# Output stage and routing of a state-space and mixture-of-experts layer, run as one pipeline over blocks of 512 tokens

**Trace summary.** How to read it: one execution, slowest core, us unless ns; L and a number is a source line. 1 busy time by engine, 2 the same in 40 slices (tenths; PEclk the granted TensorE clock), 3 DMA queues, 4 the chain that set the end, 5 groups by cost and what they waited for, 6 DMA issues and landing times. The chain is left out here.

```text
span 1938.9 us, 34132 instructions
## 1 busy us (share of the span) xinstructions
PE 1830.7 (94%) x11718; PEld 1614.7 (83%) x11718; DVE 1466.9 (76%) x2462; ACT 1132.0 (58%) x2013; POOL 1387.3 (72%) x1862
## 2 busy tenths in 40 slices
PE   5879999999999999999999999997965999999997
PEld 5867888888888888888888888886964788888886
DVE  7877887887888787888788888775564677777874
ACT  5966666666666666666666666664432433333442
POOL 4877888888788888888888888884442565656663
PEclk9989999999999999999999999999987999999998
DMA  5455345234333334334424333324655221222100
GB/s 165 172 171 132 76 92 111 63 89 100 74 89 94 80 77 97 89 76 99 89 66 108 78 74 89 74 54 116 199 193 173 72 66 50 61 54 59 60 22 22
DMA packets 139519, 180.43 MB, mean 93 GB/s; under 512 B 44609, under 2 KB 84833, under 8 KB 139361
## 3 DMA queue, kind: packets, MB, share of 16 engines
q1 hardware_dynamic: 139360, 178.42, 35.3%
HBM read 135.62 MB, written 42.76 MB: 92 GB/s over the span
## 5 line engine op out<-in xcount | busy, mean ns | idle before, releaser
L437 POOL TENSOR_SCALAR hd_dec<-hd_cum,hd_cumT 128x256 f32<-128x256 f32 (+1 forms) x1024 | 419.9, 428 | 187.7 <-DVE hd_ps_dt L939 184.9
L443 POOL TENSOR_TENSOR hd_dec<-hd_dec,hd_mask 128x512 f32<-128x512 f32 x256 | 330.7, 1292 | 21.3
L781 ACT ACTIVATE hd_m_h<-hd_ps_v 128x384 fp32r<-128x384 f32 x256 | 125.8, 491 | 338.0 <-DVE hd_ps_v L939 338.0
L552 PE MATMUL hd_ps_v<-hd_bc 128*128 128x128 f32 (+1 forms) x1536 | 283.2, 261 | 2.2 <-DVE hd_m_l L947 2.2
L929 DVE TENSOR_TENSOR hd_bc<-hd_ps_v,hd_bc 128x512 fp32r<-128x512 f32 x256 | 176.8, 691 | 140.0 <-ACT hd_bc L768 140.0
L552 PE MATMUL hd_ps_dt<-hd_bc 128*128 128x128 f32 (+1 forms) x1536 | 282.5, 261 | 0.0
L552 PEld LDWEIGHTS hd_ps_v<-hd_bc 128*128 128x128 f32 x1536 | 248.7, 189 | 13.3 <-issue 3.4
L1723 POOL TENSOR_TENSOR ffn_ch_f<-ffn_ch_f,ffn_wbc 128x512 f32<-128x512 f32 (+1 forms) x96 | 160.1, 1671 | 138.5 <-DVE ffn_ch_f L1792 131.7
L569 PE MATMUL hd_ps_v<-hd_m_h,hd_vp 128*64 128x256 f32 (+1 forms) x1024 | 256.7, 251 | 1.5 <-DVE hd_m_l L947 1.5
L552 PEld LDWEIGHTS hd_ps_dt<-hd_bc 128*128 128x128 f32 x1536 | 246.1, 189 | 0.0
L567 PE MATMUL hd_ps_v<-hd_m_l,hd_vp 128*32 128x256 f32 (+1 forms) x1024 | 234.6, 251 | 0.0
(11 more groups left out here) (262 smaller groups left out, 4784.1 us busy)
## 6 DMA issues: line engine op xcount, KB each, us to landing
hd_cum<-cum_scratch SPq DMA_DIRECT2D x64, 1024.0 KB, 8.8
hd_w_raw<-w_bc SPq DMA_DIRECT2D x32, 256.0 KB, 7.7
vT_scratch<-hd_vs SPq DMA_DIRECT2D x16, 512.0 KB, 2.9
val_scratch<-hd_vtok SPq DMA_DIRECT2D x16, 512.0 KB, 2.7
hd_vst<-val_scratch SPq DMA_DIRECT2D x128, 64.0 KB, 8.2
hd_vT<-vT_scratch SPq DMA_DIRECT2D x64, 128.0 KB, 6.6
y_scratch<-hd_yst SPq DMA_DIRECT2D x128, 64.0 KB, 2.6
out_yb<-y_scratch SPq DMA_DIRECT2D x64, 128.0 KB, 2.8
```

The costliest lines, as they stand in the source:

```text
L437: last = pool.tensor_scalar(dec[t % 3][:, s, c * SEQ:c * SEQ + w], cum[k][:, j, s * SEQ + c * P:(s + 1) * SEQ], ncumT[:, tile, g * GH + j: ...
L443: pool.tensor_tensor(tri, tri, mask[:].unsqueeze(1).unsqueeze(1).broadcast_to([P, 2, 2, P]), ALU.add).then_inc(msk_done, 1)
L552: return pe.matmul(ps_c[s][:, c * SEQ:c * SEQ + SEQ - c * P], bc[t % 2][:, keys, 0, own], bc[t % 2][:, queries, 1, seen], start=c == 1 and ...
```

**Starting point.**

| what | value |
|---|---|
| time, median of 3 runs | 1939.19 us (1935.36 to 1939.84) |
| profiled execution, its own time | 1940.7 us |
| its span in the profile | 1938.9 us |
| TensorE (PE) busy | 1830.7 us, 94% |
| VectorE (DVE) busy | 1466.9 us, 76% |
| GpSimd (POOL) busy | 1387.3 us, 72% |
| ScalarE (ACT) busy | 1132.0 us, 58% |
| granted TensorE clock, mean | 0.977 |

**Computes.**

```python
# 16 sequences x 256 tokens = 4096 tokens, DM = 256, DI = 512, E = 8 experts, 2 chosen, HID = 704
x = x + mixer(layernorm(x))            # heads: Y per head; then (Y * silu(gate)) @ W_out.T
h = layernorm(x)
logits = h @ gate_w.T                  # per token, 8 logits
topw, sel = top_k(logits, 2)
topw = softmax(topw, axis=1)           # over the 256 tokens of a sequence, for each of the two ranks
base_up, base_gate = h @ w_up.T, h @ w_gate.T
for e in range(8):                     # low-rank part of rank 16 for each expert
    c = sum(where(sel == e, topw, 0))
    h_e = silu(base_up + 2*h@up_A[e].T@up_B[e].T) * (base_gate + 2*h@gate_A[e].T@gate_B[e].T)
    mixed += c*h_e;  lora += 2*(c*h_e)@down_A[e].T@down_B[e].T
out = x + mixed @ w_down.T + lora
```

**Change tried.**

`stage_mixer_out` and `stage_route` become one stage, `stage_back`, of 11 unrolled steps. Step s holds the gate product of block s, the output product and residual of block s-1, the normalising and transposing of block s-2, and the logits of block s-3. Moments are finished for each block. The expert weights are loaded and split in steps 1 to 8, into columns of `xh` and `xl` that the gate product has read. The gate product has two PSUM banks where it had four. The routing is in two parts: blocks 0 and 1 in `stage_back`, blocks 2 to 7 in the first four steps of the experts. Block 0 of the normalised input, its masks and weights stay in SBUF. The helper passes in `Routing` are those of before, on fewer columns.

```diff
+class Routing:
+    PARTS = ((0, 2), (2, NBLK))
...
-def stage_mixer_out(nc, d, keep):
-def stage_route(nc, d, keep, expert_weights):
+def stage_back(nc, d, keep, expert_items, routing):
+        LOADS = {1: (("au", "ag", "wu"), out_w, 1), 2: (("bu", "bg"), route_w, 1), 4: (("wg",), expert_w, 2),
+                 5: (("da", "db"), expert_w, 5), 6: (("wd",), expert_w, 6)}
+        SPLITS = {3: ("bu", "bg"), 4: ("au", "ag", "wu"), 5: ("wg",), 7: ("da", "wd"), 8: ("db",)}
+        ps_g = [sc.bank(f"ps_g{k}") for k in range(2)]
...
+        @block.tensor
+            for s in range(LASTSTEP):
+                if live(s):
+                    gate(s)
+                if s == 6:
+                    pe.wait_ge(lg_done, 3)
+                    routing.turn(pe, 0, top_at, hot_at)
+                if s < NBLK and live(s - 3):
+                    logits(s - 3)
+                if live(s - 1):
+                    project_out(s - 1)
+                if s >= NBLK:
+                    logits(s - 3)
+                if live(s - 3):
+                    turn_logits(s - 3)
+                if live(s - 2):
+                    turn(s - 2)
...
+        @block.scalar
+            for s in range(LASTSTEP):
+                if live(s):
+                    for ct in range(CT):
+                        act.wait_ge(g_done, CT * s + ct + 1)
+                        at_least(act, u_done, CT * (s - 1) + ct + 1)
+                        act.activation(sg[ct][:], ps_g[ct % 2][:], ACT.Silu).then_inc(sg_done, 1)
+                if s == 0:
+                    out_w.split_hi(act, "out")
+                if live(s - 2):
+                    act.wait_ge(var_ready, s - 1)
+                    act.activation(rstd[s % 2][:], rstd[s % 2][:], ACT.Sqrt).then_inc(root_done, 1)
+                if live(s - 3):
+                    act.wait_ge(l_done, s - 2)
+                    at_least(act, lt_done, s - 3)
+                    act.activation(lgT[:], ps_l[:], ACT.Copy).then_inc(lT_done, 1)
+                if live(s):
+                    at_least(act, o_done, 2 * (s - 1))
+                    for ct in range(CT):
+                        act.wait_ge(u_done, CT * s + ct + 1)
+                        act.activation(u_h[s % 2][:, ct, :], yb[s % 2][:, ct, :], ACT.Copy).then_inc(uh_done, 1)
...             # weight splits and soften(0), then x2h of block s-2, high part of the normalised input
+        @block.vector
+            for s in range(LASTSTEP):
...             # x2l of block s-3, the low part
+                if live(s):
+                    low(s, 0)
+                    low(s, 1)
+                if live(s - 2):
+                    normalise(s - 2)
+                if live(s):
+                    low(s, 2)
+                    low(s, 3)
...
+                if live(s - 1):
+                    residual(s - 1)
...             # lg of block s-3
+                if s in (4, 5):
+                    v.wait_ge(lg_done, 2)
+                    routing.find(v, 0, s - 4)
...
 def stage_experts(nc, d, w, keep, routing):
+                if isinstance(c, int) and c == 1:
+                    routing.turn(pe, 1, top_at, hot_at)
...
+                if isinstance(c, int) and c == 2:
+                    routing.soften(act, 1, top_at, hot_at)
...
+                if isinstance(c, int) and c == 0:
+                    routing.find(v, 1, 1)
+                if isinstance(c, int) and c == 1:
+                    routing.highest(v, 1, top_at)
+                if isinstance(c, int) and c == 2:
+                    routing.share(v, 1)
-            v.wait_ge(msk_in[0], 32)
             masked_ax(0, 0, (0, 1))
+            routing.find(v, 1, 0)
             walk(v, step)
```

More of the change, by code:

```diff
@@ new lines, with __init__, tile, groups @@
+class Routing:
+    PARTS = ((0, 2), (2, NBLK))
+    def __init__(self, sc, place):
+        at = 0
+        def tile(rows, *shape):
+            nonlocal at
+            size = math.prod(shape)
+            made, at = place[0:rows, at:at + size], at + size
+            if len(shape) == 1:
+                return made
+            names = "abcd"[:len(shape)]
+            return made.rearrange(f"p ({' '.join(names)}) -> p {' '.join(names)}", **dict(zip(names, shape)))
+        most = max((b - a) * TPB for a, b in self.PARTS)
+        self.ident = tile(P, P)
+        self.lg = tile(P, TILES, E)
+        self.hot = tile(P, TILES, 2, E)
+        self.hotT = tile(P, 4, P)
+        self.cand = tile(P, most, E)
+        self.best_of = tile(P, TILES)
+        self.rank = tile(P, E)
+        self.top = [tile(P, CPS, 2, 2 * (b - a)) for a, b in self.PARTS]
+        soft = tile(4 * max(b - a for a, b in self.PARTS), SEQ)
+        self.soft = [soft[0:4 * (b - a), :] for a, b in self.PARTS]
+        self.mx, self.tot, self.inv = ([tile(4 * (b - a), 1) for a, b in self.PARTS] for _ in range(3))
+        assert at <= 4 * BLK
+        self.small_in, self.step, self.top_done, self.hot_done, self.topT_done, self.hotT_done = (
+            sc.sem(n) for n in ("small_in", "step", "top_done", "hot_done", "topT_done", "hotT_done"))
+        self.mx_step, self.mx_done, self.soft_exp, self.inv_done, self.soft_done, self.hot_copied, self.out = (
+            sc.sem(n) for n in ("mx_step", "mx_done", "soft_exp", "inv_done", "soft_done", "hot_copied", "out"))
+    def groups(self, p):
+        a, b = self.PARTS[p]
+        return range(a // 2, b // 2)
+    def find(self, v, p, r):
+        a, b = self.PARTS[p]
+        on = slice(a * TPB, b * TPB)
+        tiles = (b - a) * TPB
+        wide = [P, tiles, E]
+        best, lg, cand, step = self.best_of[:, on], self.lg[:, on, :], self.cand[:, 0:tiles, :], self.step
+        done = 9 * p + 5 * r
+        if r == 1:
+            v.scalar_tensor_tensor(lg, self.hot[:, on, 0, :], -3.0e38, lg, ALU.mult, ALU.add).then_inc(step, 1)
+            v.wait_ge(step, done)
+        v.tensor_reduce(best, lg, AX_X, ALU.max).then_inc(step, 1)
+        v.wait_ge(step, done + 1)
+        v.tensor_copy(self.top[p][:, :, r, :].rearrange("p c s -> p s c"), best.rearrange("p (s c) -> p s c", c=CPS)
+                      ).then_inc(self.top_done, 1)
+        v.tensor_tensor(cand, lg, best.unsqueeze(2).broadcast_to(wide), ALU.is_equal).then_inc(step, 1)
+        v.wait_ge(step, done + 2)
+        v.tensor_tensor(cand, cand, self.rank.unsqueeze(1).broadcast_to(wide), ALU.mult).then_inc(step, 1)
+        v.wait_ge(step, done + 3)
+        v.wait_ge(self.top_done, 2 * p + r + 1)
+        v.tensor_reduce(best, cand, AX_X, ALU.max).then_inc(step, 1)
+        v.wait_ge(step, done + 4)
+        v.tensor_tensor(self.hot[:, on, r, :], cand, best.unsqueeze(2).broadcast_to(wide), ALU.is_equal
+                        ).then_inc(self.hot_done, 1)
+        v.wait_ge(self.hot_done, 2 * p + r + 1)
+    def turn(self, pe, p, top_at, hot_at):
+        pe.wait_ge(self.top_done, 2 * (p + 1))
+        for c in range(CPS):
+            last = pe.transpose(top_at[:, c * P:(c + 1) * P], self.top[p][:, c, :, :].rearrange("p r s -> p (r s)"),
+                                self.ident)
+        last.then_inc(self.topT_done, 1)
+        pe.wait_ge(self.hot_done, 2 * (p + 1))
+        for i, g in enumerate(self.groups(p)):
+            last = pe.transpose(hot_at[:, i * P:(i + 1) * P],
+                                self.hot[:, g * 8:(g + 1) * 8, :, :].rearrange("p t r e -> p (t r e)"), self.ident)
+        last.then_inc(self.hotT_done, 1)
+    def highest(self, v, p, top_at):
+        v.wait_ge(self.topT_done, p + 1)
+        v.tensor_reduce(self.mx[p], top_at, AX_X, ALU.max).then_inc(self.mx_step, 1)
+        v.wait_ge(self.mx_step, p + 1)
+        v.tensor_scalar(self.mx[p], self.mx[p], -1.0, None, ALU.mult).then_inc(self.mx_done, 1)
+    def soften(self, act, p, top_at, hot_at):
+        act.wait_ge(self.mx_done, p + 1)
+        act.activation(self.soft[p], top_at, ACT.Exp, bias=self.mx[p], accum_out=self.tot[p]).then_inc(self.soft_exp, 1)
+        act.wait_ge(self.hotT_done, p + 1)
+        g = self.groups(p)
+        act.activation(self.hotT[:, g[0]:g[-1] + 1, :].rearrange("p b l -> p (b l)"), hot_at, ACT.Copy
+                       ).then_inc(self.hot_copied, 1)
+    def share(self, v, p):
+        v.wait_ge(self.soft_exp, p + 1)
+        v.reciprocal(self.inv[p], self.tot[p]).then_inc(self.inv_done, 1)
+        v.wait_ge(self.inv_done, p + 1)
+        v.tensor_scalar(self.soft[p], self.soft[p], self.inv[p], None, ALU.mult).then_inc(self.soft_done, 1)
+    def store(self, sp, d, p):
+        a, b = self.PARTS[p]
+        seqs = 2 * (b - a)
+        sp.wait_ge(self.hot_copied, p + 1)
+        for g in self.groups(p):
+            sp.dma_start(d["hot"][:, g * 8 * P:(g + 1) * 8 * P].rearrange("q (t l) -> t q l", t=8),
+                         self.hotT[:, g, :]).then_inc(self.out, 16)
+        sp.wait_ge(self.soft_done, p + 1)
+        for r in range(2):
+            sp.dma_start(d["soft"][r:r + 1, 2 * a * SEQ:2 * b * SEQ].rearrange("o (s l) -> (o s) l", l=SEQ),
```

(269 more changed lines are left out.)

331 lines of the change are left out of this document (69 added, 262 removed).

**Forecast.** The prediction took the kernel to be bound first by TensorE, then by latency. Its terms, 48 - 14 - 7 - 3 + 3 = 27, rounded to 28 us saved, gave 1911 us, range 1893 to 1928.

**Effect.** The kernel needs nearly the same time, 0.24% less.

The changed kernel takes 1933.83 us (median of 17 runs, 1926.82 to 1938.02) where the kernel before takes 1938.33 us (17 runs, 1934.24 to 1940.55): a ratio of 0.9976, 95% interval 0.9966 to 0.9986. It is faster by 4.5 us, not by the 28 us forecast; 1933.83 lies above the range of 1893 to 1928. The profiled execution took 1933.49 us (span 1931.7 us, mean granted clock 0.98); that of the kernel before took 1940.7 us, 2.4 above its median, so differences between the two traces come out a little larger than those between the medians.

The account below looks back on a forecast made before the run.

Parts of the forecast that it names:

- The room: From 1420 to 1500 us, routing and hand-over: about 48 of 80 us are waits and slow clock, not all regained.
- the loop of "about 16 us a step": Output steps: u_h after lgT, low passes, normalise, residual, x2l, logits; 16 us against TensorE's 14.5, losing about 7 over five steps.
- 14.5 us of TensorE work: Output steps with the routing's TensorE work put in: TensorE's own work per step, 14.5 us.
- Small moment passes add about 1 us.: VectorE in the output steps: about 1 us on top of 6.2 us a block and some 5 us of routing.
- The drain: After the last output product, block 7's chain of residual, moments, root, normalise, transpose, split, logits: 14 us.
- The hand-over to the experts: Experts' first steps: routing amid them costs 3 us, the mask wait behind x2l gives 3 us back.
- The prediction's case for a slower kernel: Output steps: in-order engines with two gate banks stall to 20 us, 5 more in eight steps, about 1951 us; slower 0.07.

Follow-up runs that it names:

- GpSimd's product an eighth: The changed kernel with GpSimd's product of y and silu(gate) over an eighth of the columns only, the rest left out: 1917.77 us, 0.9893 of the kernel before.

**Why the prediction was wrong.**

The forecast was 1911 us, in a range of 1893 to 1928; the change gave 1933.83 us against 1938.33. The main cause is that the pipeline's step is set by a loop through VectorE, whose passes wait while GpSimd's passes run beside them. With the logits put behind the output product, so that this loop is opened, the kernel took 1919.93 us, with the same arithmetic; with the loop kept and GpSimd's weight splits cut to an eighth of their columns, 1915.18 us; with both, 1912.78 us, about what had been forecast. The kernels with cut splits leave out most of the weights' low parts: they show what the splits cost and are no kernels to use.

- **The room.** The prediction counted 48 us of waits and slow clock between 1420 and 1500 us before, and meant to get 27 back (the forecast says 28). That room was real: with order and splits both changed, the stretch from the first gate product to the experts took 139.1 us, 26.2 less than the 165.3 us of before. In the changed kernel it took 159.9 us, 5.4 less.
- **The step that failed: the loop of "about 16 us a step", at a cost of 7 us over five steps, with nothing put down for GpSimd's passes beside it.** The loop itself was named rightly: lgT (ScalarE's copy of the logits, one a step), then u_h (the high part of y times silu(gate)), the low passes that take its low part, normalise, residual, x2l (the low part of the normalised input), logits, and lgT again. So was what closes it, u_h behind lgT in ScalarE's queue. Its size was wrong. Successive lgT stood 19.6, 22.1, 15.4, 16.2 and 20.6 us apart, 93.9 us in all. Five steps of the prediction's 14.5 us of TensorE work are 72.5 us, so the five steps lost about 21 us and not 7. With the splits cut and the order kept, the same five took 76.7 us.
- **Inside the longest step.** The 22.1 us are 1.2 from lgT to the first low pass, 1.2 for two low passes, 2.4 for normalise, 4.5 for two low passes, 2.9 for residual and statistics, 4.1 for the moments, 1.6 for the logits' copy and the best of eight, 1.3 for x2l, and 3.0 for the logits. Without GpSimd beside them, normalise takes 1.6, two low passes 1.2 and the moments 0.9 us; that is 7.3 us of the 22.1. Another 1.6 us is the clock: TensorE had waited 5.1 us for x2l, and the six logits matmuls came 0.43 us apart, as at 1.2 GHz, instead of 0.23 us, as at 2.4 GHz (granted clock 0.53 from 1418 to 1420 us). Without these two the loop would have taken about 13.2 us, an estimate from these passes: less than the 14.5 us of TensorE's work, so that it would not have set the step.
- **"Small moment passes add about 1 us."** They took 4.1 us where GpSimd's products ran beside them. The prediction took the mean of 951 ns in the kernel before as a low pass's own time; with the splits cut to an eighth two of them took 1.29 us, or 0.65 us each, so that the longer ones are waiting. And it let the weight splits, which the change put beside normalise and low passes, cost nothing.
- **Why it stuck.** Late low passes made the residual late; so the moments fell into the next step's products, which made x2l late, then the logits, then the next low passes. In the loop of 15.4 us GpSimd's split began only with the second pair of low passes and ran beside the residual, which it does not hold up; the moments were over 1.5 us before the products began. In the loop of 16.2 us GpSimd had nothing to split. In the one of 20.6 us it had, and TensorE waited 4.0 us for the residual. This fits that taking away either GpSimd's splits or most of its products gave most of the gain (1915.18 and 1917.77 us); that one delay feeds the next in this way is read from the one trace and was not tested by itself.
- **The drain, put at 14 us, was too small.** From the last output product to the experts took 19.1 us. In the four variants (logits late, splits an eighth, both, GpSimd's product an eighth) the part behind block 5's lgT took 15.4 to 15.9 us against 17.7, so about 2 us of it is the lower clock in which the last transposes and logits ran (granted clock 0.50 from 1480 to 1489.5 us; with the logits moved it was 1.00 in this part); the other 3 us were an estimate too low for three rounds of transpose, split, logits and copy.
- **The hand-over to the experts, put at nothing on balance (3 us lost, 3 gained), was right in the balance.** Their time from first product to end went from 443.5 to 442.2 us; no run measured the two terms apart. In the variants it was 439.2 to 439.5 us, with a granted clock of 1.00 in the experts' first 10 us where the changed kernel had 0.73.
- **The prediction's case for a slower kernel** was that the engines, each in order with two gate banks, stall on one another in steps of 20 us. Steps of 19.6, 22.1 and 20.6 us did come, in the loop where GpSimd's passes met VectorE's, and not from the banks: after step 1 a wait on a bank was 0.3 us.

The Trainium skill, page "SBUF — State Buffer", section "SBUF: two separate sides", says that VectorE and GpSimd share a pair of ports as "an exclusive lock, not a bandwidth split", held for the whole instruction. The trace agrees: with the logits moved, a VectorE pass over four numbers a row and GpSimd's split beside it both show 3.46 us. GpSimd waits too: the same split took 4.01 us in the changed kernel, where a low pass had begun just before it. The same section says that of VectorE's passes those in a two-port mode contend with GpSimd, and those with two inputs in SBUF do against a GpSimd pass that reads SBUF. The trace agrees there as well: the residual, with one input in PSUM, takes 0.68 us whether GpSimd works or not, and x2l likewise. In which mode the passes with a single input in SBUF ran that were held up, such as normalise, no trace shows.

**What to carry to other kernels.**

When work is moved beside other work, add up each engine's queue around the loop that closes a step, not its busy share, and ask for every VectorE pass which GpSimd pass will run at the same time: a tiny pass can cost as much as GpSimd's whole pass. A chain of small dependent passes is the worst place for it, since each of them can be held up anew. If an off-path product such as these logits stands in the queue ahead of what the next step needs, put it behind.

**What the runs showed that was not expected.**

A VectorE pass over 128x4 numbers took 0.15 to 0.17 us alone and 1.15, 1.24 or 3.46 us beside GpSimd passes of 1.25 and 3.46 us. In the longest step each of the three long moment passes ended within 0.05 us of the end of a GpSimd product (at 1411.16, 1412.39 and 1413.60 us, the products at 1411.12, 1412.36 and 1413.58). Long passes came behind a wait and without one (1.18 and 1.24 us), with short ones of 0.15 us among them. The statistics pass kept its 0.42 us beside GpSimd throughout. And a wait that TensorE had in the loop was paid for twice: 3.6 and 5.1 us of waiting, and then 3 us instead of 1.4 for the logits in the longest step, at the lower clock.
